# Row numbers of a slot kept in sixteen columns and copied four slots ahead of the scatter

## The edit

`ret` has sixteen columns instead of four. The copy of a slot is made before the scatter four slots ahead of it, instead of two slots ahead, so four copies instead of two are made before the first scatter of a layer. The copy waits for its rows to be loaded, and no longer for a scatter. Nothing else is changed; the number of copies and of scatters is the same.

```diff
--- before.py
+++ after.py
@@ -46,6 +46,7 @@
 DROP = -1e30
 RSQRT_SEED = 1597463007.0
 XBUF = 4
+IDS = 16
 SUM0 = 32
 UNITS = (1, 0, 3, 2, 5, 4, 7, 6)
 NPASS = -(-NS // XBUF)
@@ -257,7 +258,7 @@
         halves = v_heads[:, 3 * F + 2 * P:4 * F]
         ya = v_heads[:, 4 * F:4 * F + 2 * D]
         ys = v_heads[:, 5 * F:5 * F + XBUF * RW]
-        ret = sb("ret", XBUF, I32)
+        ret = sb("ret", IDS, I32)
         moments, hrs, yst = sb("moments", 2), sb("hrs", 3), sb("yst", 6)
         back = xn_both[:]
         back1 = k_heads[:, 0:2 * NT * RW]
@@ -536,22 +537,22 @@
             def return_rows(k, s, j):
 
                 m = r[k]
-                n = j % XBUF
+                n, i = j % XBUF, j % IDS
                 wait_alone(pool, consts_ready, (m["y_ready"], s + 1), (m["ret_ready"], s + 1))
-                gp.indirect_dma_start(out=yslots[:, :], out_offset=bass.IndirectOffsetOnAxis(ap=ret[:, n:n + 1], axis=0),
+                gp.indirect_dma_start(out=yslots[:, :], out_offset=bass.IndirectOffsetOnAxis(ap=ret[:, i:i + 1], axis=0),
                                       in_=ys[:, n * RW:(n + 1) * RW], in_offset=None).then_inc(m["returned"][n], 16)
 
             def copy_ids(k, s, j):
 
                 m = r[k]
-                n = j % XBUF
-                wait_alone(pool, consts_ready, (m["loaded"][n], uses(k, s, j) + 16), (m["returned"][n], uses(k, s, j)))
-                gp.tensor_copy(ret[:, n:n + 1], xs[:, n * RW + D:][:, 0:1].bitcast(I32)).then_inc(m["ret_ready"], 1)
+                n, i = j % XBUF, j % IDS
+                wait_alone(pool, consts_ready, (m["loaded"][n], uses(k, s, j) + 16))
+                gp.tensor_copy(ret[:, i:i + 1], xs[:, n * RW + D:][:, 0:1].bitcast(I32)).then_inc(m["ret_ready"], 1)
 
             def copy_and_return(k, s, j, left):
 
-                if left > 2:
-                    copy_ids(k, s + 2, j + 2)
+                if left > XBUF:
+                    copy_ids(k, s + XBUF, j + XBUF)
                 return_rows(k, s, j)
 
             for k in range(2):
@@ -562,7 +563,7 @@
                 else:
                     for g in range(G):
                         place_rows(k, g)
-                for s in range(2):
+                for s in range(XBUF):
                     copy_ids(k, s, s)
                 for s in range(NS):
                     copy_and_return(k, s, s, NS - s)
```

## The program it belongs to

```python
# layer 0
h = gelu(einsum('nd,edh->enh', tokens, W1) + b1[:, None, :])
out_all = einsum('enh,ehd->end', h, W2) + b2[:, None, :]
out = sum(weights[..., None] * out_all[global_idx, arange(N)[:, None]], axis=1)

# layer 1
h = layernorm(relu(einsum('td,edf->etf', xt, W1) + b1[:, None, :]), g1, be1)
y = layernorm(relu(einsum('etf,efd->etd', h, W2) + b2[:, None, :]), g2, be2)
gate = (one_hot(idx, E) * probs[..., None]).sum(axis=1)
out = einsum('te,etd->td', gate, y)
```

## Where the time went without the edit

| what | before |
|---|---|
| median of 3 runs | 512.66 us (509.46 to 514.05) |
| profiled execution, its own time | 513.47 us |
| span of the profile | 511.7 us |
| busy: TensorE, VectorE, ScalarE, GpSimd | 410.6, 287.8, 233.9, 166.9 us |
| mean granted TensorE clock | 0.907 of full speed |
| copies into `ret`, line 549 | 78 of 191 ns median; first and last start at 178.7 and 486.7 us |
| scatters to `yslots`, line 541 | 78 of 979 ns median; first and last start at 186.3 and 492.6 us |
| scatters of layer 0 between 210.26 and 249.76 us | 20, thus 19 steps of 2.08 us |
| scatters of layer 1 between 395.26 and 488.40 us | 32, thus 31 steps of 3.00 us |
| steady steps of layer 1: scatters at 452.79, 455.88, 458.58, 461.29 and 464.07 us | 3.09, 2.70, 2.71 and 2.78 us |
| TensorE busy, 220 to 230 us and 445 to 455 us | 9.11 and 8.20 of 10 us |
| GpSimd busy, 220 to 230 us and 445 to 455 us | 4.96 and 4.43 of 10 us |
| TensorE busy, 190 to 260 us | 65.66 of 70 us |

### Profiler output for the unedited kernel

One profiled execution on the slowest core, in us unless ns is written; L12 is line 12 of the kernel. 1 busy time (PEld: TensorE's weight loads), 2 busy tenths in 40 slices (PEclk: granted clock), 3 DMA queues, 4 the chain that ended last, 5 costly groups with the idle time before them and its releaser, 6 DMA issues. The chain is left out here.

```text
span 511.7 us, 11192 instructions
## 1 busy us (share of the span) xinstructions
PE 410.6 (80%) x2743; PEld 294.8 (58%) x2743; DVE 287.8 (56%) x1228; ACT 233.9 (46%) x691; POOL 166.9 (33%) x285
## 2 busy tenths in 40 slices
PE   8796999999869698999998869884797878888710
PEld 4343334444658497989983545532387777878600
DVE  6953247685676800111114988867057767776746
ACT  2235243353302155656663222312088768887704
POOL 6100000023526424545650004556215334443420
PEclk9979899999879988999999887887799989998955
DMA  4736010102102545576636000112435544545226
GB/s 127 211 102 211 0 30 18 48 14 76 34 16 62 154 128 163 162 192 191 186 108 170 2 1 26 40 37 91 126 85 136 143 129 111 149 136 142 74 81 193
DMA packets 52886, 52.50 MB, mean 103 GB/s; under 512 B 7843, under 2 KB 38135, under 8 KB 52823
## 3 DMA queue, kind: packets, MB, share of 16 engines
q1 hardware_dynamic: 46056, 41.29, 30.1%
q0 software_dynamic: 4544, 9.61, 5.4%
q10 hardware_dynamic: 2223, 0.90, 0.7%
HBM read 38.68 MB, written 13.08 MB: 101 GB/s over the span
## 5 line engine op out<-in xcount | busy, mean ns | idle before, releaser
L541 POOL DMA_INDIRECT yslots<-v_heads,ret x78 | 80.2, 1029 | 100.6 <-issue 36.4
L1187 ACT ACTIVATE v_heads<-ps,vec_t 128x128 f32<-128x128 f32 x312 | 89.4, 369 | 38.7 <-PE ps L576 37.5
L576 PE MATMUL ps<-w,v_heads 128*128 (+1 forms) x702 | 97.7, 279 | 6.5 <-DVE v_heads L1741 4.3
L576 PEld LDWEIGHTS ps<-w,v_heads 128*128 128x128 f32 x702 | 89.3, 196 | 12.0 <-DVE v_heads L1741 9.3
L576 PE MATMUL ps<-xs_t,w 128*128 128x128 f32 x624 | 89.3, 289 | 0.0
L576 PEld LDWEIGHTS ps<-xs_t,w 128*128 128x128 f32 x624 | 81.7, 204 | 0.0
L533 POOL DMA_INDIRECT xslots<-rows,row_both x32 | 31.0, 968 | 127.4 <-DVE row_both L1584 96.6
L576 PE MATMUL ps<-pick,nothing 128*128 128x512 bf16 x213 | 57.4, 428 | 6.7 <-DVE packed_i L1618 6.7
L1729 DVE TENSOR_TENSOR v_heads<-ps,b_all 128x128 f32<-128x128 f32 x39 | 11.4, 292 | 77.1 <-PE ps L576 77.1
L533 POOL DMA_INDIRECT xslots<-v_heads,row_both x32 | 30.8, 962 | 61.9 <-DVE row_both L1584 44.0
L579 PE MATMUL ps<-ident,xs 128*128 128x128 f32 x78 | 24.5, 314 | 28.3 <-DMA xs<-xslots 26.2
(11 more groups left out here) (292 smaller groups left out, 621.6 us busy)
## 6 DMA issues: line engine op xcount, KB each, us to landing
w<-in_L_ffn_W SPq DMA_DIRECT2D x78, 256.0 KB
xs<-xslots SPq DMA_DIRECT2D x78, 66.0 KB, 1.9
k_heads<-yslots SPq DMA_DIRECT2D x8, 264.0 KB, 4.8
xn_both<-yslots SPq DMA_DIRECT2D x8, 256.0 KB, 5.0
yslots<-v_heads,ret POOLq DMA_INDIRECT x78
x<-in_x SPq DMA_DIRECT2D x4, 256.0 KB, 4.7
out<-x SPq DMA_DIRECT2D x4, 256.0 KB, 2.3
inverses<-lanes SPq DMA_DIRECT2D x3, 256.0 KB, 3.2
```

What stands on the lines that cost most here:

```text
L541: gp.indirect_dma_start(out=yslots[:, :], out_offset=bass.IndirectOffsetOnAxis(ap=ret[:, n:n + 1], axis=0), in_=ys[:, n * RW:(n + 1) * RW] ...
L576: return te.matmul(o, a, b, start=start, stop=stop, **kw)
L1187: last = sc_.activation(two(hid, j, F)[:, c * P:(c + 1) * P], bank(j % 2, c * P, (c + 1) * P), ACT.Gelu if k == 0 else ACT.Relu, bias=b1_t ...
```

## Expected

It took layer 0 as bounded by TensorE (busy 65.66 of 70 us) and layer 1 by VectorE's serial work (2.82 us a slot). 512.7 - 3 - 2.5 = 507.2 us, raised to 508.0 for the clock; range 503.0 to 513.0.

## On the chip

The kernel now needs 1.9% less time.

The changed kernel takes 503.2 us (median of 10 runs) against 512.17 us for the kernel before (10 runs); the ratio is 0.9805, 95% interval 0.9765 to 0.9845. It is faster by 2%: the medians differ by 9.0 us, about twice the 4.7 us forecast. Medians take in all runs of a kernel; every ratio is that of the means of its fast runs, without those more than 1.5% above the fastest.

The account below looks back on a forecast made before the run.

Parts of the forecast that it names:

- the chain and where it starts: Layer 1's slots: result of slot s-7, scatter, copy, load, turn take 4.6 us; after the change the load hangs on s-9.
- the load would soon wait for TensorE alone: Loads of rows in the slots: issued about 5.5 us earlier than now, and soon waiting only for TensorE itself.
- the waits are worth less than their sum: TensorE's waits for rows: of 4.7 us in layer 0 at most 4.3 to be had, of 12.0 in layer 1 5.6.
- the floor of layer 1: Layer 1's slots: VectorE's serial work paces steady steps at a mean of 2.82 us, against 3.00 over 31 steps.
- layer 1's term: Layer 1's slots: 2.5 us gained, out of 5.6 us to be had, part of that owed to a lower clock stretch.
- Layer 0's term: Layer 0's slots: 3 us gained, of at most 4.3, as TensorE waits 4.7 us for rows and is busy 65.66 of 70.
- the addition: Whole kernel: the sum of 507.2 us raised to 508, as a fuller TensorE may be granted less clock.

## Afterwards

### Why the prediction was right about the way and wrong about the size

**The main cause.** The kernel is faster, at 0.9805 of the time before (interval 0.9765 to 0.9845), mainly because in layer 1 the load of a slot's rows hangs on the result nine slots back instead of seven. TensorE waited 13.0 us for rows in that layer's slots and now not once; from first to last scatter the layer takes 107.32 us instead of 111.75. The distance of the copy does this and not the wait for a scatter: beside the kernel before, two more profiles with the copy two slots ahead in layer 1 show 111.66 and 110.65 us, the first of them with no wait for a scatter, and five with the copy four ahead show 107.10 to 107.41, one of them with such a wait. With the change in layer 1 alone the kernel took 502.85 us, ratio 0.9857 (0.9791 to 0.9923), as good as the whole change beside it, 0.9866 (0.9792 to 0.9940).

**Right: the chain and where it starts.** The prediction followed the load of a slot's rows back: result of the slot seven back, its scatter, the copy behind it, load and turn, 4.6 us in all. It said that after the change the load would hang on the result nine slots back. The trace of the changed kernel shows that: such a result ends at 420.82 us, the load starts at 423.55, and the turn at 430.75 comes 7.2 us behind the load. One part was not borne out, that the load would soon wait for TensorE alone: SyncE still waited for the copy, 24.5 us in 27 times from 355 to 485 us, but this no longer reached TensorE in the slots.

**Right: the waits are worth less than their sum.** The prediction set the floor of layer 1 by VectorE's serial work, at 2.82 us a slot. After the change the layer takes 107.32 us for 38 steps, 2.82 us each (2.86 in the 31 steps that the prediction counted), and TensorE waits 15.0 us for VectorE's sum of squares where it waited 4.3. The 13.0 us gave 4.4. Most of the waits were worth nothing: from the 15th scatter of the layer to the 29th the kernel before lost only 0.05 us to the changed one, though TensorE waited for rows eight times in that stretch (420 to 462 us), 4.4 us in all.

**Wrong: layer 1's term, 2.5 us where 4.4 were measured.** The prediction saw 5.6 us to be had in 31 steps, from 3.00 to 2.82 us a slot, and took less than half, since part was owed to a stretch at a lower clock. It treated that stretch as something apart from the waits, which would stay. It was their doing, and most of the term was there. Of the 4.4 us, 2.6 were lost from the 12th to the 15th scatter of the layer, at a wait of 2.73 us, and 1.3 from the 29th to the 31st, at a wait of 1.88 us; behind both TensorE ran at half clock. With the change in layer 0 alone, TensorE waited only 0.86 us for the slot of the second place, the clock stayed full, and these two steps took 6.19 us, against 6.16 in the changed kernel. In three kernels with the copy two slots ahead in layer 1 TensorE waited 2.73, 2.93 and 2.77 us at the first place, where GpSimd is some 3 us late with a scatter; each time the matmuls behind ran at 1.2 GHz for some 3.5 us. The changed kernel has the same late scatter, no wait and no fall: its granted clock is 1.00 from 370 to 470 us, where the kernel before had 0.83 from 410 to 420 and from 460 to 470. Made by hand in layer 0 of the changed kernel, a wait of 3.32 us was followed by the same fall (eight matmuls in 1.92 us instead of 1.06), one of 1.44 us was not. How the 2.6 and 1.3 us divide between the wait and the half clock behind it was not measured. The same 31 steps of layer 1 now take 88.76 us instead of 93.14, so 4.4 of the 5.6 us were there.

**Layer 0's term, 3 us, is not settled.** The first pair of profiles shows 4.8 us (81.90 to 77.07), and the kernel before lost 3.8 of them from the 7th scatter to the 9th. There TensorE waited 2.35 us for the eleventh slot's rows and ran at half clock behind it. The prediction took all of TensorE's 4.7 us of waits in this layer for loads held back by a copy; half of it was this one wait, and it was something else, a transfer that was slow to land:

```profile
195.75 0.33 SPq L428 DMA_DIRECT2D xs<-xslots  x1
...
201.15 0.43 PE L579 MATMUL ps<-ident,xs 128*128 128x128 f32 x1 [2.35 <-DMA xs<-xslots]
```

The load was issued 5.4 us ahead of the turn, where the median from issue to landing is 2.6 us in the slots of this layer; in the same stretch a scatter was so slow to land that GpSimd stood 2.65 us. A second look at the old order in layer 0 has no such event and shows 78.38 us, beside 76.05 and 77.72 us in two more looks at the new one. So the share is 0.7 us at the least and 5.9 at the most by these looks, and with the change in layer 0 alone the ratio of 0.9973 (0.9934 to 1.0012) can't be told from none.

**Wrong: the addition.** From a sum of 507.2 us the prediction went up to 508, as a fuller TensorE might be granted less clock. The clock went the other way in the profiled slots: 1.00 against 0.98 in those of layer 0, 0.97 against 0.95 in those of layer 1. The Trainium skill (TensorE: Matmul & The Clock Gate, section "What's actually happening") says that the throttled state is the default and that "activity releases the throttle"; the change in the clock seen here, up with fuller slots, agrees.

**Open.** The measured gain of the whole change is 9 to 10 us in the first comparison (before at 512.17 us) and some 6.8 us (0.0134 of 510.86) when both kernels were run again. With the change in layer 1 alone, beside those runs, it is 7.3 us (0.0143 of 510.86; by the interval 3.9 to 10.7). The slots account for 4.4 us in layer 1 and 0.7 to 5.9 in layer 0; for layer 1 alone that leaves 2.9 us without a place, which is within the interval. In the first pair another 1.3 us are there already at the first turn of layer 0 (178.61 to 177.30 us), ahead of the first copy; whether that is chance was not tried.

### What to carry to other kernels

A small step that stands behind a late engine in program order can hold a load that has nothing to do with it: follow a load back from its wait to the result that it really hangs on, count the slots between, and move the step until the load has a few microseconds in hand (here 7.2 us from load to turn instead of 1.8). The floor by the next engine (here 2.82 us a slot of VectorE) says what the waits are worth, and the sum of the waits does not: a stretch with eight short ones lost 0.05 us, and two long ones with half clock behind them cost 3.9. A stretch at half clock right behind a long wait belongs to the wait, and goes when it goes. Before a wait is put down to a late issue, look when the load was issued.

### What the runs showed of the hardware

From the first to the last scatter of a layer, the eight profiles have 18 waits of TensorE for rows that are longer than 1.2 us. The clock stayed at 2.4 GHz behind eleven of them, of 1.24 to 1.65 us, and fell to 1.2 GHz behind seven, of 1.87, 1.88, 2.35, 2.73, 2.77, 2.93 and 3.32 us. GpSimd started the eleventh scatter of layer 1 after 3.75 us of idle time before the change and 3.74 us after it, against 1.4 to 1.8 us at most of the others; what holds it there was not looked into.
